# Quantising a hidden pair in one 128x1408 pass, and the quantised layer-norm pair multiplied on VectorE and turned by DMA

**Trace summary.** How to read it: one execution, slowest core, us unless ns; L and a number is a source line. 1 busy time by engine, 2 the same in 40 slices (tenths; PEclk the granted TensorE clock), 3 DMA queues, 4 the chain that set the end, 5 groups by cost and what they waited for, 6 DMA issues and landing times.

```text
span 1675.9 us, 29040 instructions
## 1 busy us (share of the span) xinstructions
PE 1358.2 (81%) x9586; PEld 985.8 (59%) x9586; DVE 1347.9 (80%) x3203; ACT 901.8 (54%) x1387; POOL 737.6 (44%) x707
## 2 busy tenths in 40 slices
PE   2457688898887988888888888888898898898865
PEld 1334466666665766665665665665665666665643
DVE  4464589888989898888979898898989888878765
ACT  2363555655564755656564665656564665654310
POOL 4654354454535454453545353453445354422220
PEclk7678799999999999999999999999999999999987
DMA  4110112212121212212121212213121212112112
GB/s 130 25 52 15 45 26 48 73 39 79 42 78 42 79 33 49 73 39 79 42 74 39 67 45 49 79 32 85 42 71 42 55 56 48 42 32 45 42 41 50
DMA packets 171453, 88.98 MB, mean 53 GB/s; under 512 B 152230, under 2 KB 154662, under 8 KB 171302
## 3 DMA queue, kind: packets, MB, share of 16 engines
q1 hardware_dynamic: 171302, 87.02, 20.8%
HBM read 36.67 MB, written 12.58 MB: 29 GB/s over the span
## 4 chain that ended last, share of the span: by engine, by line
issue 34%; POOL 27%; DVE 19%; PE 13%; ACT 4%; DMA 2%; POOLq 1%; DVEq 0%; SPq 0%; ACTq 0%
POOL ffn_v L415 5%; PE rows L649 5%; PE gu L649 5%; POOL rstd L431 3%; DVE hq L1092 3%; POOL vsum L496 3%; POOL vdiff L471 3%; POOL pair_v L390 2%; DVE ffn_r L943 2%; POOL hsum L487 2%; POOL grad L478 2%; POOL grad L467 2%; DVE ffn_r L956 2%; DVE ffn_r L952 1%; PE energy L649 1%
## 5 line engine op out<-in xcount | busy, mean ns | idle before, releaser
L649 PE MATMUL energy<-xnT,yT 128*128 128x512 f16 (+1 forms) x1152 | 242.6, 369 | 128.7 <-DVE prob L1048 116.9
L546 ACT ACTIVATE prob<-prob,negmax 128x768 f32<-128x768 f32 x96 | 90.0, 937 | 349.2 <-DVE prob L1048 349.1
L415 POOL TENSOR_TENSOR ffn_v<-gated,ffn_s 128x704 f32<-128x704 f32 x96 | 133.1, 1387 | 303.3 <-DVE ffn_s_lo L1083 303.3
L649 PEld LDWEIGHTS energy<-xnT,yT 128*128 128x128 f16 x1152 | 120.4, 108 | 244.2 <-DVE prob L1048 129.6
L554 ACT ACTIVATE gated<-gu,w_size 128x352 f32<-128x352 f32 x192 | 106.3, 554 | 241.0 <-PE gu L649 240.5
L649 PE MATMUL rows<-dT,stage 128*128 128x256 f16 x1728 | 212.9, 279 | 21.8 <-DMA stage<-hq 21.8
L649 PE MATMUL gu<-gT,xqT 128*128 128x352 f16 x1152 | 210.6, 320 | 22.0 <-DVE gated L1061 22.0
L649 PE MATMUL gu<-uT,xqT 128*128 128x352 f16 x1152 | 213.4, 324 | 0.0
L649 PE MATMUL rows<-vo,probT 128*128 128x256 f16 x1728 | 208.7, 276 | 0.0
L649 PEld LDWEIGHTS rows<-dT,stage 128*128 128x128 f16 x1728 | 173.5, 101 | 51.9 <-issue 24.0
L649 PEld LDWEIGHTS rows<-vo,probT 128*128 128x128 f16 x1728 | 171.5, 99 | 27.2 <-issue 0.3
(11 more groups left out here) (141 smaller groups left out, 2774.1 us busy)
## 6 DMA issues: line engine op xcount, KB each, us to landing
img<-in_x_dram SPq DMA_DIRECT2D x16, 1512.0 KB
out_dram<-res SPq DMA_DIRECT2D x48, 256.0 KB, 2.1
h<-in_txt_dram SPq DMA_DIRECT2D x32, 256.0 KB, 2.9
stage<-hq SPq DMA_TRANSPOSE x96, 3.7
w_in<-in_L_ffn_w_gate_dram SPq DMA_DIRECT2D x1, 704.0 KB
w_in<-in_L_ffn_w_up_dram SPq DMA_DIRECT2D x1, 704.0 KB
w_in<-in_L_ffn_w_down_dram SPq DMA_DIRECT2D x1, 704.0 KB
img<-in_x_dram SPq DMA_DIRECT2D x32, 9.0 KB
```

What stands on the lines that cost most here:

```text
L415: nc.gpsimd.tensor_tensor(mixed(ffn_v[:, t]), mixed(gated[:, t]), over_mixed(ffn_s[:, t, 3]), ALU.mult)\
L546: nc.scalar.activation(prob[:, t, :], prob[:, t, :], ACT.Exp, bias=negmax[:, t:t + 1], scale=-1.0, accum_out=rowsum[:, t:t + 1]).then_inc( ...
L649: return nc.tensor.matmul(o, l, r, start=first, stop=last, skip_group_check=True)
```

**Old kernel.**

| | before |
|---|---|
| time, median of 3 runs | 1678.86 us (1673.27 to 1679.51) |
| profiled execution | 1677.73 us, span 1675.9 us |
| TensorE matmul (PE) | 1358.2 us, 81%, 9586 instructions |
| VectorE (DVE) | 1347.9 us, 80%, 3203 instructions |
| ScalarE (ACT) | 901.8 us, 54%, 1387 instructions |
| GpSimd (POOL) | 737.6 us, 44%, 707 instructions |
| mean granted TensorE clock | 0.921 of full speed |
| chain that ended last | issue 34%, POOL 27%, DVE 19%, PE 13% |

**Reference program.**

```python
def fp4_quant_dequant(x):            # blocks of 16 along the last dim
    scale = jnp.maximum(jnp.max(jnp.abs(xb), axis=-1, keepdims=True) / 6.0, 1e-12)
    idx = jnp.searchsorted(_MID, jnp.abs(xb / scale))
    return (_GRID[idx] * jnp.sign(xb / scale) * scale).reshape(shape)
def ffn(x, w_gate, w_up, w_down):    # 256 -> 704 -> 256
    h = silu(fp4_linear(x, w_gate)) * fp4_linear(x, w_up)   # fp4_linear quantises x and w
    return fp4_linear(h, w_down)
h = concat([sum_c hypot(sobel_x(x), sobel_y(x)), txt], axis=1)       # (16, 768, 256)
h = h + attention(layernorm(h))
h = h + ffn(layernorm(h))
```

**Patch.** The two hidden tiles of a pair become one 128x1408 operand: one set of block scales, one GpSimd multiply, one rounding chain; the two products by the high and the low scales stay per tile. The quantisation of a pair starts at the head of the slot after its gate products, and the output of its second tile is finished one slot later; both down products move to the end of TensorE's slot, one of them behind the last gate product. The quantised layer-norm pair is multiplied on VectorE by a high and a low part of its scales into 16-bit halves (`xq`), which one DMA transpose turns into `xqT`; the GpSimd multiply, the TensorE transposes and subtraction and the ScalarE copies of that pair go. GpSimd no longer waits for the hidden products before `vsum` and `hsum`. The multiply that made `s[:, 1]` goes for both operands (the weights keep it), with constants folded in `w_unit`. `diag` and `wscale` now lie in `ffn_v`.

```diff
 # SyncE
+            def turn_xq(i, q):
+                sp.wait_ge(pair_quantised, 2 * i + 2)
+                sp.sem_inc(hq_released, 1)
+                sp.dma_start_transpose(xqT[:, q].rearrange("p q a k t -> p (q a k) t"),
+                                       xq[:, :].rearrange("p q n -> p (q n)")).then_inc(xq_turned, 16)
...
+                    turn_hq(J - 4, 0)
+                    turn_hq(J - 4, 1)
+                if there(J, -1):
+                    turn_xq(J - 1, (j - 1) % PAIRS)
 # GpSimd
-            def ffn_arg_of(f, t):
-                pool.wait_ge(ffn_scaled, 2 * f + t + 1)
-                nc.gpsimd.tensor_tensor(mixed(ffn_v[:, t]), mixed(gated[:, t]), over_mixed(ffn_s[:, t, 3]), ALU.mult)\
+            def ffn_arg_of(f):
+                pool.wait_ge(ffn_scaled, f + 1)
+                nc.gpsimd.tensor_tensor(mixed(ffn_v[:]), mixed(gated[:]), over_mixed(ffn_s[:, 3]), ALU.mult)\
...
-                if there(J, -1):
-                    pool.wait_ge(pair_rounded, J - 1 + 1)
-                    times_blocks(pair_v[:], pair_r[:, 2], pair_s[:, 1]).then_inc(pair_quantised, 1)
...
-                if there(J, -3):
-                    ffn_arg_of(J - 3, 0)
-                    pool.wait_ge(ffn_quantised, 4 * (J - 3) + 2)
 # ScalarE
-                if there(J, -2):
-                    turned_copy(xq_dst[0], turn[:, 0, :], xq_turned, J - 2 + 1, xq_hi)
...
-                if there(J, -2):
-                    turned_copy(xq_dst[1], turn[:, 0, :], xq_rest, J - 2 + 1, xq_lo)
 # TensorE
-                if there(J, -2):
-                    pe.wait_ge(pair_quantised, J - 2 + 1)
...
-                            last = flip(pair_v[:, i * P:(i + 1) * P], turn[:, 0, i * P:(i + 1) * P], i == 0)
-                    last.then_inc(xq_turned, 1)
...
-                    down(J - 4, 1, 1)
...
                     attend(J, par, 0, 0)
+                if there(J, -4):
...
+                    down(J - 4, 0, 1)
                 if there(J, -3):
                     gate_up(1, 1)
+                if there(J, -4):
...
+                    down(J - 4, 1, 0)
 # VectorE
+                def hidden_scales(f):
+
+                    dve.wait_ge(gated_ready, 4 * f + 4)
+                    largest = block_max(unmixed(gated[:]), ffn_s[:, 0].rearrange("p (m n) -> p m n", n=MIX))
+                    mark = block_scales(ffn_s, largest)
+                    settle(mark)
+                    nc.vector.reciprocal(ffn_s[:, 3], ffn_s[:, 2]).then_inc(ffn_scaled, 1)
+                    return mark
...
                 if old:
                     gate(J - 4, 1, 1)
-                    hidden_scales(J - 4, 1)
+                    scaled_blocks = hidden_scales(J - 4)
                 if att:
                     row_max(0)
...
+                if old:
+                    row_scales(largest)
+                if att:
+                    row_max(1)
+
+                if old:
+                    dve.wait_ge(ffn_arg, J - 4 + 1)
+                    mark = upper_half(ffn_v[:], ffn_r)
+                    mark = exponent(ffn_r, mark)
+                    mark = rounding_constant(ffn_r, mark)
+                if ffn and att:
+                    gate(J - 3, 0, 0)
                 if old:
                     mark = add_constant(ffn_r, mark)
                     mark = tick(grid_value(ffn_r, mark))
...
+                    products(J - 4, 0, mark)
                     products(J - 4, 1, mark)
...
+                if ffn:
+                    gate(J - 3, 0, 1)
                 if att:
 
                     dve.wait_ge(exp_ready, 2 * J + 2)
...
-                    grid_value(pair_r, mark).then_inc(pair_rounded, 1)
+                    settle(pair_high)
+                    tick(nc.vector.tensor_tensor(pair_s_lo[:], pair_s[:, 2], pair_s_hi[:], ALU.subtract))
+                    mark = tick(grid_value(pair_r, mark))
+                    if there(J, -2):
+                        dve.wait_ge(xq_turned, 16 * (J - 1))
+                    settle(mark)
+                    for part, sp_ in enumerate((pair_s_hi, pair_s_lo)):
+                        nc.vector.tensor_tensor(mixed(xq[:, part, :]), mixed(pair_r[:, 0]), over_mixed(sp_[:]),
+                                                ALU.mult).then_inc(pair_quantised, 1)
```

More of the change, by code:

```diff
@@ L115, in early_fusion_kernel @@
         pair_v = sb("pair_v", [P, 2 * D])
-        pair_r = sb("pair_r", [P, 3, 2 * D], BF16)
+        pair_r = sb("pair_r", [P, 2, 2 * D], BF16)
         pair_s = sb("pair_s", [P, 4, PBLK])
+        pair_s_hi = sb("pair_s_hi", [P, PBLK], BF16)
+        pair_s_lo = sb("pair_s_lo", [P, PBLK], F16)
+        xq = sb("xq", [P, 2, 2 * D], F16)
         xqT = sb("xqT", [P, PAIRS, 2, 2, KT, P], F16)
-        gated = sb("gated", [P, 2, INNER])
-        ffn_v = sb("ffn_v", [P, 2, INNER])
+        gated = sb("gated", [P, 2 * INNER])
+        ffn_v = sb("ffn_v", [P, 2 * INNER])
         hq = sb("hq", [P, 2, 2, KC * P], F16)
[L122 to L125, removed]
+        ffn_r = sb("ffn_r", [P, 2, 2 * INNER], BF16)
+        ffn_s = sb("ffn_s", [P, 4, 2 * FBLK])
+        ffn_s_hi = sb("ffn_s_hi", [P, 2 * FBLK], BF16)
+        ffn_s_lo = sb("ffn_s_lo", [P, 2 * FBLK], F16)
         row_s = sb("row_s", [P, 2, 2])
@@ L134, in early_fusion_kernel @@
         w_size = sb("w_size", [P, 5, 2])
+        w_unit = sb("w_unit", [P, 3])
         neg_qk = sb("neg_qk", [P, 1])
         wmax = sb("wmax", [P, 2])
-        diag = sb("diag", [P, P])
+        diag = ffn_v[:, 4 * P:5 * P]
         w_in = sb("w_in", [P, 4, KT, D])
@@ L352, in slot @@
                     load_image(b + 2)
[L353 to L356, removed]
+                if there(J, -5):
+                    bo, _ = batch_of(b, j, -5)
+                    q = (j - 5) % PAIRS
+                    sp.wait_ge(down_taken, 2 * (J - 5) + 2)
                     dst = out[bo][0:IMG_TOKENS].rearrange("(p r) d -> p r d", p=P) if q == 0 else \
@@ L401, in weight @@
                     pool.wait_ge(w_rounded, n + 1)
[L402 to L411, removed]
-            def ffn_arg_of(f, t):
-                pool.wait_ge(ffn_scaled, 2 * f + t + 1)
-                nc.gpsimd.tensor_tensor(mixed(ffn_v[:, t]), mixed(gated[:, t]), over_mixed(ffn_s[:, t, 3]), ALU.mult)\
+                    step = INNER if n == 2 else cols
+                    for f0 in range(0, cols, step):
+                        f, fb = slice(f0, f0 + step), slice(f0 // BLK, (f0 + step) // BLK)
+                        last = nc.gpsimd.tensor_tensor(unmixed(w[:, f]), plain(wr[0:parts, 0, f]),
+                                                       s[:, 1, fb].rearrange("p (m n) -> p m n", n=MIX).unsqueeze(3)
+                                                       .broadcast_to([parts, step // BLK // MIX, MIX, BLK]), ALU.mult)
+                    last.then_inc(w_quantised, 1)
+            def ffn_arg_of(f):
+                pool.wait_ge(ffn_scaled, f + 1)
+                nc.gpsimd.tensor_tensor(mixed(ffn_v[:]), mixed(gated[:]), over_mixed(ffn_s[:, 3]), ALU.mult)\
                     .then_inc(ffn_arg, 1)
@@ L450, in slot @@
                         .then_inc(channel_sum, 1)
+                if there(J, -4):
+                    ffn_arg_of(J - 4)
+                if there(J, -1):
+                    pool.wait_ge(ln2_var, J - 1 + 1)
+                    if there(J, -2):
+                        pool.wait_ge(pair_ready, J - 1)
+                    scale_shift(moments2, spread_eps2, rstd2, shift2, ln2_rstd)
                 if there(J, -1):
                     pool.wait_ge(pair_scaled, J - 1 + 1)
-                    times_blocks(pair_v[:], pair_x[:], pair_s[:, 3]).then_inc(pair_arg, 1)
+                    nc.gpsimd.tensor_tensor(mixed(pair_v[:]), mixed(pair_x[:]), over_mixed(pair_s[:, 3]), ALU.mult)\
+                        .then_inc(pair_arg, 1)
                 if there(J, 4):
@@ L551, in silu @@
                     act.wait_ge(gate_up_ready, 4 * f + 2 * t + a + 1)
[L552 to L555, removed]
+                    if t + a == 0 and (not isinstance(f, int) or f > 0):
+                        act.wait_ge(ffn_arg, f)
+                    at = t * INNER + a * HALF
+                    nc.scalar.activation(gated[:, at:at + HALF], gu[:, 0, 0:HALF], ACT.Silu,
+                                         scale=w_unit[:, 0:1]).then_inc(silu_ready, 1)
                 def square(g):
@@ L594, in slot @@
                     for t in range(2):
-                        last = normalise(pair_x[:, t * D:(t + 1) * D], h1[:, pp, 2 * pq + t, :], rstd2, shift2, t)
+                        last = normalise(unmixed(pair_x[:, t * D:(t + 1) * D]), plain(h1[:, pp, 2 * pq + t, :]), rstd2,
+                                         shift2, t)
                     last.then_inc(pair_ready, 1)
-                if there(J, -2):
-                    turned_copy(xq_dst[1], turn[:, 0, :], xq_rest, J - 2 + 1, xq_lo)
                 if there(J, 3):
@@ L778, in gate_up @@
                     if t + a == 0:
```

(134 more changed lines are left out.)

49 lines of the change are left out of this document (8 added, 41 removed).

**Outcome.** New time over old: 1.1009, so slower.

The changed kernel takes 1845.58 us (1843.21 to 1847.58, 4 runs) against 1676.15 us of the kernel before (median of 4): ratio 1.1009 (1.0979 to 1.104), 169 us slower.

The account below looks back on a forecast made before the run. The prediction took VectorE to bound the 31.6 us slot, through order as much as work. Savings of 0.5 + 0.8 + 0.7 = 2.0 us a slot, 80 us over about 42 slots, gave 1598 us, 8 times in 10 between 1535 and 1665.

Parts of the forecast that it names:

- TensorE's second energies waited 2.9 us a slot for VectorE's first row maximum: TensorE's second energies: the later down product gives about 2 us more room, so most of the 2.9 us goes.
- VectorE would save 0.5 us of work a slot and a wait of 0.8 us for GpSimd's argument: VectorE: joint instructions and dropped multiplies save 1.8 us, pair products and scales cost 1.3; the 0.8 us wait goes.
- the sum: VectorE's gain a slot: 0.5 + 0.8 + 0.7 = 2.0 us, over about 42 full slots 80 us.
- One stalled multiply a slot less gives 1.5 us: VectorE's hidden block scales: one 1686 ns multiply instead of two; half the gain lost to GpSimd's additions meeting the pair's chain.
- The rival: GpSimd's additions back to back stall the pair's chain, 2 us a slot more, time 1730 us; slower given 0.15.
- VectorE gains 2.0 us a slot and TensorE can follow: Whole slot: VectorE's 2.0 us saving becomes time because TensorE keeps up, 80 us over about 42 full slots.

Follow-up runs that it names:

- the two base runs: Kernel before and changed kernel, each with plain copies in place of its DMA transposes: 1670.28 us (ratio 0.9967) and 1843.37 us (ratio 1.0992).

**Why the prediction was wrong.**

The change made the kernel 10% slower because its new order of work let the engines wait for each other, and because GpSimd's image additions came to lie on VectorE's quantisation of the pair. Three small edits of order, which take no work out, bring it from 1843 to 1614 us, 3.6% under the kernel before (all with plain copies for the DMA transposes, which change neither kernel by more than 0.4%, and on three chips, on which the kernel before took 1674 to 1678 us):

| what was put right in the changed kernel | time | gain |
|---|---|---|
| nothing | 1843 us | |
| GpSimd's additions held until the pair is quantised, in two slots of three | 1767 us | 76 us |
| ScalarE's copy of the next layer norm ahead of the second exponential | 1788 us | 55 us |
| VectorE's first gate product behind the hidden products | 1775 us | 69 us |
| additions and copy | 1722 us | 121 us |
| copy and gate | 1713 us | 130 us |
| all three | 1614 us | 229 us |

The main cause is the order on ScalarE and VectorE: its two edits give 130 us alone and 153 us (1767 to 1614) when the additions are already held back. The collision gives 76 us alone and 99 us (1713 to 1614) as the last.

- *TensorE's second energies waited 2.9 us a slot for VectorE's first row maximum, and most of that would go.* Right: 58.4 us in 600 became 5.9.
- *VectorE would save 0.5 us of work a slot and a wait of 0.8 us for GpSimd's argument.* Right in kind: a joint addition takes 880 ns against twice 512, and the wait is gone. The four hidden products also fell from 712 to some 520 ns each, 0.8 us a slot that the sum did not have and that no run explains. With all three edits the time, 1614 us, lies near the 1598 us of the forecast, but that does not show the count to be right: the copy and gate edits were not tried in the kernel before, and TensorE's granted clock in the stretch 600 to 1200 us was 1.00 against 0.95.
- *One stalled multiply a slot less gives 1.5 us, of which the additions take back half.* Wrong in sign: the sum put a gain of 0.7 us a slot here, but about 2.9 us a slot of held time went and 4.8 came. The rival, additions back to back on the pair's chain for 2 us a slot more, named the mechanism and its size; its 1730 us has no working (2 us over 42 slots are 84 us, which from 1677 gives 1761), and with the order of copy and gate put right and the additions left the kernel took 1713 us. What it lacked was the cost of the order. The multiply fell from 1686 to 206 ns, but the same additions, 3.4 us each, now hold the pair's subtraction (3458 ns, its twin 426) and first product (2236 ns, the second 414): 4.8 us a slot. The diff shows why: the GpSimd multiply that was taken out waited for the rounded pair, and so had kept the additions behind it. The Trainium skill, "SBUF — State Buffer", Who interferes with whom, says that VectorE instructions with two SBUF inputs, or in a two-port mode, contend with GpSimd for a port pair that the first to issue holds for its whole length; this trace agrees, with a subtraction begun 0.02 us behind an addition of 3.42 us that took 3.69 us.
- *VectorE gains 2.0 us a slot and TensorE can follow.* This is the step that failed. The sum added savings of busy time and never followed the new order from engine to engine. It counted what the down product gives where it goes and not what it leaves: it had stood in TensorE's order while ScalarE copies the next layer norm, and without it TensorE waited 3.5 us a slot there (1.1 before), since that copy is queued behind an exponential that waits for the second row maximum. With the copy put ahead of that exponential alone the kernel took 1788 us, 55 less. No run put the down product back, so how much of this wait is the lost filler, and how much the energies' old wait moved one step on, is not shown. And it passed over the first gate product (VectorE's multiply by ScalarE's silu), moved ahead of the rest of the hidden rounding: VectorE stood 3 us for it with ready work behind (with the gate alone moved behind the hidden products 1775 us, 69 less), which made the statistics of the next pair late, and through GpSimd and ScalarE the probabilities on TensorE (35.7 us of wait in 600 with the gate there, 2.3 with it behind the hidden products, additions and copy put right in both).
- *Only part of each wait is time.* Stalls of about 4 us a slot taken away by holding the additions gave 1.6 us; 58.8 us of wait for the copy became 19.0 and 20.5 at two places. The three gains add, and a little more (200 us alone, 229 together), so they are three costs and not one wait seen three times.
- *TensorE's clock* was no term of the sum. TensorE had 1.1 us a slot less to do and was busy 27.1 us a slot against 27.2, with the granted clock at 0.94; up to some 1 us of the 3.7 us that a slot got longer may be the lower clock level, an estimate worked out in the last section, and no run separates it from the waits.

Open: additions and gate without the copy were not run together, so the price of the copy as the last edit is not known. That the three edits would do the same with the DMA transposes in place is argued from the two base runs and was not measured. Nor was either kernel run with shorter additions, or the kernel before with the copy and the gate moved.

**What to carry to other kernels.**

Before a wait or an instruction is moved or dropped, ask what it kept apart: a multiply on GpSimd that looked like pure cost was also the gate that held long additions off VectorE's chain, and a matrix product stood where TensorE would else wait for another engine's copy. Where every engine works in a fixed order, a saving of busy time is worth nothing until the chain from engine to engine has been followed through a whole slot; an instruction that waits should stand behind the work that is ready. When a reduced-work change comes out slower with equal busy times, try the order before giving up the change: here three edits of order turned +10% into -3.6% (with plain copies for the transposes).

**What the runs showed of the hardware.**

The stall belongs to the addition and not to an instruction: with VectorE's first gate product alone moved behind the hidden products, the pair's subtraction and products were back at 425 ns, and the stall had gone to a multiply of two columns and a 16-bit operation of the chain (VectorE of that run, 600 to 1200 us).

```profile
L1194 DVE TENSOR_SCALAR rinv<-rinv,w_size 128x2 f32<-128x2 f32 x18 | 41.1, 2283 | 0.6
L929 DVE TENSOR_SCALAR pair_r<-pair_r 128x512 uint16<-128x512 uint16 x18 | 38.5, 2141 | 0.6
```

TensorE's granted clock differs between the kernels. The stretch 600 to 1200 us (length, busy time of PE, PEld, DVE, ACT, POOL, then the granted clock) of the kernel after:

```profile
600.00:1200.00 600.00, 461.07 (x3284) 331.77 (x3283) 466.10 (x924) 306.11 (x457) 215.12 (x213) 0.94 0.25 59
```

and of the kernel with all three edits:

```profile
600.00:1200.00 600.00, 516.07 (x3908) 378.60 (x3907) 471.43 (x1096) 359.59 (x539) 258.42 (x252) 1.00 0.19 70
```

In the kernel after, behind a wait of 3.63 us, six gate products took 1.97 us, where the same six took 1.06 us in the slot before: granted 0.50 and 1.00, the two levels of 1.2 and 2.4 GHz.

```profile
974.01 0.61 PE L675 MATMUL turn<-xnT,neg_ident 128*128 128x256 f16 x2 [3.63 <-ACT xnT L539]
974.41 1.97 PE L644 MATMUL gu<-gT,xqT 128*128 128x352 f16 x6
```

```profile
974.41:976.38 1.97, 1.97 (x8) 1.06 (x7) 0.00 (x0) 1.95 (x4) 0.00 (x0) 0.50 0.00 0
940.12:941.18 1.06, 1.06 (x10) 0.70 (x9) 0.12 (x1) 1.06 (x3) 0.00 (x0) 1.00 0.88 334
```

The kernel before has 0.95 over the same stretch, close to the 0.94 after, but there the lower level fell less on work: its gate and up products took 315 and 325 ns in the mean, 351 and 349 in the kernel after, 313 and 312 with all three edits. TensorE was busy 25.8 us a slot with all three edits (516.07 us in 20 slots, granted 1.00) and 27.1 after (461.07 in 17); before it was 27.2 (517.16 in 19), of which the dropped transposes and subtraction were 1.1. By these rows the lower level made TensorE's work about 1.3 us a slot longer after and 0.3 before, an estimate. How much of that reached the time, in the loss and in what the three edits gave, was not measured by itself.
